# The order of one step on the tensor engine: values, scores, maximum products, against values, maximum products, scores

## The chip, the cores and the metric

One Trainium2 chip, one of its cores. The metric is the device time in microseconds (us) of one execution of the whole program. Before the change it is 2000.46 us, the median of three runs (1992.63 to 2002.98).

The engines are named as in the profile: PE (TensorE, matmuls), PEld (TensorE's weight loads), DVE (VectorE), ACT (ScalarE), POOL (GpSimd) and SP (SyncE, which issues DMAs).

## The reference, cut to what matters

One transformer block over 4096 tokens of 256 features, all in float32. The attention has 16 heads of 16 features.

```python
x = L0_attn_x                                  # (1, 4096, 256)
# attention of the normalised x
q, k, v = (proj(Wq, bq), proj(Wk, bk), proj(Wv, bv))
scores = jnp.einsum('bhqd,bhkd->bhqk', q, k) * scale
scores = jnp.where(causal[None, None], scores, jnp.float32(-100000.0))
attn = jax.nn.softmax(scores, axis=-1)
out = jnp.einsum('bhqk,bhkd->bhqd', attn, v)   # then @ Wo + bo
x = x + _layernorm(attn_out, axis=-1)
# feed-forward: relu(h @ W1 + b1) @ W2 + b2, inner width 1024
x = x + _layernorm(ffn_out, axis=-1)
```

## The kernel before, in words

The kernel has three stages: layer norm and the projections for q, k and v; the attention; then output projection, layer norms and feed-forward. The change lies in the attention, which takes some three quarters of the time.

**Units and steps.** A unit is a pair of heads (8 pairs) and a chunk of 512 queries (8 chunks), 64 in all. The chunks of a pair run upward in even pairs and downward in odd ones. A unit of chunk c has 4(c+1) steps, one for each block of 128 keys up to its own queries. This gives 1152 steps, each of which PE goes through in one written-out order.

**What a step holds.** It has up to three parts on PE.

- *Transposed scores*, `score_exp(s, h)` (matmul at L778), one for each head of the pair: keys on the partitions, up to 512 queries along the bank. They go to a ring of three banks. ACT takes the exponential of each (L617) and writes `prob`. A score's matmul waits until ACT has read what stood in its bank three scores before. In the last four steps of a unit the future queries are cut off, so the scores have 512, 384, 256 and 128 columns.
- *Maximum products*, `score_max(e, h)` (L798), again one for each head: queries on the partitions, up to 512 keys along the bank. They find the maximum of each query's scores for a unit that comes later, and so run some 20 to 39 entries ahead of the step. An entry `e` takes one of two slots of two banks each (`free_entry` waits for the slot), and DVE reduces both banks at once (`row_max`, L1053). Entries on the diagonal get two more small matmuls for each head that hide the future (`hide_future`, L789). Most steps have one entry, 19 early steps have two, 39 late ones none.
- *Values*, `values(q, half)` (L851): probabilities times v for two key blocks and two heads, eight matmul instructions for half of the queries. They belong to scores issued three or four steps earlier, wait for ACT's exponentials (and POOL's mask on the diagonal), and add into one bank that all steps of the unit share.

The two heads of a score or of a maximum product lie on partitions 0 to 63 and 64 to 127 of the array.

**What comes once in a unit.** The last quad of a unit has one half only, so the step after it has no values. In that step ACT first copies the accumulator (`copy_acc`, L623), ahead of that step's exponentials; the next unit's first values wait for this copy. Two steps later PE transposes the copied sums (`turn_sums`, L831) into a slot of the maxima's ring, for which it waits until DVE has reduced the entry before last. Elsewhere in a unit PE transposes the split maxima of a coming unit (`turn_shift`, L822); ACT copies them (L631) and SP sends them by DMA into the score operands.

**What sets the order.** Each engine has its instructions in a fixed order, and semaphores between the engines are counts that follow from it. The entries of a step come from `entries_at`, worked out ahead from due times. The loop that the change touches is the one over `s` in `block.tensor`.

Of the kernel before, what the change touches and what calls it, by code (L numbers as in the profile page):

```python
# [21 lines left out]
def sandwich_block_kernel(nc, x, Wq, bq, Wk, bk, Wv, bv, Wo, bo, W1, b1, W2, b2, out):  # L22
    fp32, bf16, fp32r = mybir.dt.float32, mybir.dt.bfloat16, mybir.dt.float32r
    ALU, ACT, AX = mybir.AluOpType, mybir.ActivationFunctionType, mybir.AxisListType

    P = 128
    _, S, D = x.shape
    F = W1.shape[1]
    H = 16
# [62 lines left out]
    def values_step(q, half):  # L92

        u, jq = QUADS[q]
        return 2 * (q + BEHIND) + (half if jq < 2 * UNITS[u][1] + 1 else 0)
# [22 lines left out]
    def exp_col(c, j):  # L118

        return max(0, j - TC * c) * P  # L120

    def max_cols(c, t, b):

        return CH if b < c else (t + 1) * P
# [6 lines left out]
    def halves(q):  # L131

        u, jq = QUADS[q]
        return [1] if jq == 2 * UNITS[u][1] + 1 else [0, 1]
# [14 lines left out]
    with ctx:  # L149
# [78 lines left out]
        def bank(n):  # L228
            return ps[:, n, :]
# [318 lines left out]
        def _(act):  # L548
# [59 lines left out]
            def high_weights(n):  # L608
                hi, _, w = W3_PIECES[n]
                nc.scalar.activation(hi, w, ACT.Copy).then_inc(w3_hi, 1)  # L610
# [87 lines left out]
        def _(pe):  # L698
# [68 lines left out]
            def score_exp(s, h):  # L767

                u, j = STEPS[s]
                p, c = UNITS[u]  # L770
                n, col = exp_slot[s] + h, exp_col(c, j)
                if j == 0 and h == 0:

                    pe.wait_ge(shift_in[u % 2], (u // 2 + 1) * 64)
                if n >= EXP_BANKS:
                    pe.wait_ge(score_read, n - EXP_BANKS + 1)
                row = h * HALF_P
                mm(bank(EXP_BANK + n % EXP_BANKS)[:, col:CH], ks[p % 2][row:row + AUG, j * P:(j + 1) * P],  # L778
                   qs[p % 2][row:row + AUG, c * CH + col:(c + 1) * CH], start=True, stop=True).then_inc(scores_filled, 1)

            def max_bank(e, h):
                return bank(2 * (entry_slot[e] % RING_SLOTS) + h)

            def hide_future(e, h):

                u, t, b = ENTRIES[e]
                at, row = t * P, h * HALF_P
                for rows in range(2):
                    last = mm(max_bank(e, h)[:, at:at + P], ident_rows[row:row + HALF_P, rows, :],  # L789
                              future_rows[row:row + HALF_P, rows, :], start=False, stop=(rows == 1))  # L790
                last.then_inc(ring_filled, 1)

            def score_max(e, h):

                u, t, b = ENTRIES[e]
                p, c = UNITS[u]
                i, cols, row = c * TC + t, max_cols(c, t, b), h * HALF_P
                last = mm(max_bank(e, h)[:, 0:cols], qs[p % 2][row:row + PROD, i * P:(i + 1) * P],  # L798
                          ks[p % 2][row:row + PROD, b * CH:b * CH + cols], start=True, stop=(b < c))
                if b < c:  # L800
                    last.then_inc(ring_filled, 1)
                else:
                    hide_future(e, h)

            def free_entry(e):

                u, t, b = ENTRIES[e]
                p, c = UNITS[u]
                if u % C == 0 and t == 0 and b == 0 and p:
                    pe.wait_ge(stack_in[p % 2], (1 + p // 2 * C) * STACK_DMAS * 16)  # L810
                if p == 0 and c == C - 2 and t == 0 and b == 0:
                    pe.wait_ge(stack_in[0], STACK_DMAS * 16)
                if entry_slot[e] >= RING_SLOTS:
                    pe.wait_ge(ring_read, entry_slot[e] - RING_SLOTS + 1)

            def turn_shift(u):

                n = shift_slot[u]
                pe.wait_ge(negm_split, 3 * u + 3)
                if n >= EXP_BANKS:  # L820
                    pe.wait_ge(score_read, n - EXP_BANKS + 1)
                tr(bank(EXP_BANK + n % EXP_BANKS)[0:4 * TC, 0:P], negm_parts[:, u % 2, :],  # L822
                   identf[:, :]).then_inc(scores_filled, 1)

            def turn_sums(u):

                r = sums_slot[u]
                pe.wait_ge(acc_copied, u + 1)
                pe.wait_ge(ring_read, r - RING_SLOTS + 1)
                for t in range(TC):  # L830
                    last = tr(bank(2 * (r % RING_SLOTS))[:, t * P:(t + 1) * P], acc_s[:, u % 2, t * P:(t + 1) * P],  # L831
                              identf[:, :])
                last.then_inc(ring_filled, 1)

            def values(q, half):

                u, jq = QUADS[q]
                p, c = UNITS[u]
                if jq == 0 and u:

                    pe.wait_ge(acc_copied, u)
                last_step = 2 * q + 1
                pe.wait_ge(score_read, exp_slot[last_step] + 2)
                if last_step in diagonals:

                    pe.wait_ge(mask_done, diagonals[last_step])
                for h in range(2):
                    for k in range(2):
                        group = 32 * (2 * h + k)
                        first, end = value_cols(c, jq, k, half)  # L850
                        last = mm(bank(ACC_BANK)[group:group + HD + 1, first:end], vh[:, 2 * jq + k, 2 * p + h, :],  # L851
                                  prob[:, q % QUADS_IN_RING, h, k, first:end], start=(jq == 0 and half == 0),
                                  stop=(jq == 2 * c + 1))
                last.then_inc(pv_done, 1)
# [7 lines left out]
            for s in range(-PROLOGUE, NS + TAIL):  # L862
                if s == 0:
                    pe.wait_ge(v_evacuated, 2 + 2 * C)
                q = s // 2 - BEHIND
                for half in halves(q) if 0 <= q < NQ else ():
                    if values_step(q, half) == s:
                        values(q, half)
                es = list(entries_at[s])
                scored = 0 <= s < NS  # L870
                if scored:
                    score_exp(s, 0)
                    score_exp(s, 1)
                for e in es:
                    free_entry(e)
                    score_max(e, 0)
                    score_max(e, 1)
                if s in sums_at:
                    turn_sums(sums_at[s])
                if s in shift_at:  # L880
                    turn_shift(shift_at[s])
# [290 lines left out]
```

## Time and profile before

| | before |
|---|---|
| median of three runs | 2000.46 us |
| the profiled execution, all of it | 1983.52 us |
| its span | 1981.8 us |
| PE busy | 1801.2 us, 91% |
| DVE busy | 1563.3 us, 79% |
| ACT busy | 1352.1 us, 68% |
| values on PE (L851), 8704 matmuls | 683.3 us |
| scores on PE (L778), 2304 matmuls | 609.4 us |
| maximum products on PE (L798), 2304 matmuls | 497.0 us |
| maxima on DVE (L1053), 1152 | 1287.6 us, 1136 ns each |
| exponentials on ACT (L617), 2304 | 1168.0 us, 561 ns each |
| mean granted clock of PE | 0.965 |

Busy times of matmuls overlap, since several run in the array at once, and their ends are modelled. The start of a weight load (PEld) is the surest mark of where PE stands, so distances between such starts are what one reads to time a step. An idle time that a row shows in square brackets is that of the row's engine just before it, with what ended it.

### The profile page before, as it was taken

To read this page: it belongs to the slowest core of one execution; us is meant where nothing else is said; L and a number is where in the kernel's file an instruction comes from. 1 tells how busy PE (TensorE), PEld (TensorE's weight loads), DVE (VectorE), ACT (ScalarE), POOL (GpSimd) and SP (SyncE) were. 2 spreads that over 40 slices of the span, in tenths; PEclk is the share of its full clock that TensorE was granted. 3 is DMA by queue.
4 is the path that set the end of the run, shared out by engine and by line. 5 is a ranking of instruction groups with operands and counts; after the bars stand their busy time and mean duration, and the time that the engine had idled before them with its cause. 6 is when DMAs were issued, how large, how long until landed. Compare 5 with 4: busy or idle time off the path is not lost.

```text
span 1981.8 us, 41600 instructions
## 1 busy us (share of the span) xinstructions
PE 1801.2 (91%) x16576; PEld 862.0 (43%) x16576; DVE 1563.3 (79%) x1891; ACT 1352.1 (68%) x2702; POOL 310.4 (16%) x631
## 2 busy tenths in 40 slices
PE   5930999999999999999999999999999999879997
PEld 5810333333433333334433333443333333468886
DVE  6640899998888999987899998878998676367764
ACT  3310677888777888887778888877887788634542
POOL 4200310000121000001210000112000001124533
PEclk9955999999999999999999999999999899989999
DMA  6741000010001001100010001001100200000000
GB/s 218 240 116 52 2 1 2 2 40 27 2 9 42 18 2 23 28 18 2 26 30 13 2 25 41 2 2 33 34 2 18 70 1 2 2 1 21 21 21 22
DMA packets 42119, 61.19 MB, mean 31 GB/s; under 512 B 7960, under 2 KB 23704, under 8 KB 41560
## 3 DMA queue, kind: packets, MB, share of 16 engines
q1 hardware_dynamic: 33304, 51.01, 8.5%
q10 hardware_dynamic: 8640, 7.74, 1.2%
q8 instruction: 123, 2.02, 0.4%
q14 instruction: 52, 0.43, 0.1%
HBM read 37.10 MB, written 20.97 MB: 29 GB/s over the span
## 4 chain that ended last, share of the span: by engine, by line
PE 76%; DVE 8%; ACT 6%; DMA 5%; SPq 3%; issue 2%; ACTq 0%; POOL 0%; DVEq 0%
PE ps L851 28%; PE ps L778 22%; PE ps L798 11%; DVE mx L1053 4%; ACT prob L617 4%; PE ps L915 3%; PE ps L933 3%; DMA qs<-shift 3%; PE ps L831 2%; DMA qk_parts<-parts 2%; PE ps L789 2%; ACT acc_s L623 2%; PE ps L718 1%; PE ps L901 1%; SPq L400 1%
## 5 line engine op out<-in xcount | busy, mean ns | idle before, releaser
L1053 DVE TENSOR_REDUCE mx<-ps 128x2 f32<-128x1024 f32 (+3 forms) x1152 | 1287.6, 1136 | 246.0 <-PE ps L798 151.5
L617 ACT ACTIVATE prob<-ps 128x512 f32<-128x512 f32 (+3 forms) x2304 | 1168.0, 561 | 376.5 <-PE ps L778 343.2
L851 PE MATMUL ps<-prob,vh 128*17 128x256 f32 x8704 | 683.3, 380 | 13.3 <-ACT acc_s L623 13.0
L778 PE MATMUL ps<-qs,ks 50*128 50x512 f32 (+3 forms) x2304 | 609.4, 477 | 71.4 <-DMA qs<-shift 49.1
L798 PE MATMUL ps<-ks,qs 48*128 48x512 f32 (+3 forms) x2304 | 497.0, 394 | 37.9 <-DVE parts L1009 30.6
L778 PEld LDWEIGHTS ps<-qs,ks 50*128 50x128 f32 x2304 | 247.8, 184 | 567.9 <-ACT prob L617 458.8
L851 PEld LDWEIGHTS ps<-prob,vh 128*17 128x17 f32 x8704 | 144.4, 95 | 320.1 <-ACT prob L617 165.5
L798 PEld LDWEIGHTS ps<-ks,qs 48*128 48x128 f32 x2304 | 241.9, 189 | 53.2 <-issue 31.0
L505 POOL TENSOR_SCALAR_AFFINE_SELECT prob<-prob 128x256 f32<-128x256 f32 x256 | 104.1, 406 | 557.8 <-ACT prob L617 556.5
L533 POOL TENSOR_TENSOR h_lo<-h_raw,h_hi 128x512 fp32r<-128x512 f32 x64 | 91.7, 1442 | 131.1 <-ACT h_hi L668 129.5
L485 POOL CAST negm_hi<-negm 128x8 fp32r<-128x8 f32 x64 | 12.1, 190 | 516.1 <-ACT prob L617 337.5
L512 POOL TENSOR_TENSOR attn_sb<-osum,rden 128x128 f32<-128x128 f32 x64 | 25.7, 402 | 380.8 <-DVE rden L1075 380.8
L789 PE MATMUL ps<-future_rows,ident_rows 64*128 64x128 bf16 x1024 | 81.8, 227 | 0.0
L661 ACT ACTIVATE std<-mv,eps_t 128x4 f32<-128x4 f32 x24 | 7.1, 296 | 89.0 <-DVE mv L985 89.0
L933 PE MATMUL ps<-w_hi,h_hi 128*128 128x256 f32 x256 | 63.7, 287 | 0.0
L933 PE MATMUL ps<-w_lo,h_hi 128*128 128x256 f32 x256 | 62.6, 282 | 0.0
L667 ACT ACTIVATE h_raw<-ps,b_t 128x512 f32<-128x512 f32 x64 | 44.1, 689 | 22.8 <-PE ps L915 19.3
L831 PE MATMUL ps<-identf,acc_s 128*128 128x128 f32 x256 | 41.7, 286 | 12.1 <-DVE mx L1053 10.2
L789 PEld LDWEIGHTS ps<-future_rows,ident_rows 64*128 64x128 bf16 x1024 | 34.2, 98 | 41.5 <-issue 34.1
L933 PEld LDWEIGHTS ps<-w_lo,h_hi 128*128 128x128 f32 x256 | 49.0, 191 | 0.1
L933 PEld LDWEIGHTS ps<-w_hi,h_hi 128*128 128x128 f32 x256 | 48.9, 191 | 0.1
L915 PE MATMUL ps<-xn2T_hi,w_hi 128*128 128x512 f32 x128 | 43.3, 419 | 3.0 <-ACT h_hi L668 1.5
(97 smaller groups left out, 1095.1 us busy)
## 6 DMA issues: line engine op xcount, KB each, us to landing
qk_parts<-parts SPq DMA_DIRECT2D x32, 512.0 KB, 4.3
qs<-qk_parts SPq DMA_DIRECT2D x98, 64.0 KB
ks<-qk_parts SPq DMA_DIRECT2D x98, 64.0 KB
x<-in_L_attn_x SPq DMA_DIRECT2D x8, 512.0 KB, 5.9
qs<-shift SPq DMA_DIRECT2D x256, 2.0 KB
x_sb<-in_L_attn_x ACTq DMA_DIRECT2D x8, 512.0 KB, 7.7
out_dram<-y SPq DMA_DIRECT2D x8, 512.0 KB, 2.9
qs<-qk_parts SPq DMA_DIRECT2D x96, 32.0 KB
```

The lines of the kernel that those rows point to most:

```text
L505: g.affine_select(out=block, in_=block, compare_op=ALU.is_ge, fill=0.0, base=0, pattern=[[0, 2], [1, P]], channel_multiplier=-1).then_inc( ...
L533: g.tensor_tensor(h_lo[:, f, :], h_raw[:, f % H_RAW, :], f32(h_hi[:, f, :]), ALU.subtract).then_inc(h_low, 1)
L617: nc.scalar.activation(prob[:, s // 2 % QUADS_IN_RING, h, s % 2, col:CH], bank(EXP_BANK + n % EXP_BANKS)[:, col:CH], ACT.Exp).then_inc(sco ...
L667: nc.scalar.activation(h_raw[:, f % H_RAW, :], bank(4 + f % 2), ACT.Relu, bias=b1_t[:, f:f + 1])
L778: mm(bank(EXP_BANK + n % EXP_BANKS)[:, col:CH], ks[p % 2][row:row + AUG, j * P:(j + 1) * P], qs[p % 2][row:row + AUG, c * CH + col:(c + 1) ...
L789: last = mm(max_bank(e, h)[:, at:at + P], ident_rows[row:row + HALF_P, rows, :], future_rows[row:row + HALF_P, rows, :], start=False, stop ...
L798: last = mm(max_bank(e, h)[:, 0:cols], qs[p % 2][row:row + PROD, i * P:(i + 1) * P], ks[p % 2][row:row + PROD, b * CH:b * CH + cols], star ...
L831: last = tr(bank(2 * (r % RING_SLOTS))[:, t * P:(t + 1) * P], acc_s[:, u % 2, t * P:(t + 1) * P], identf[:, :])
L851: last = mm(bank(ACC_BANK)[group:group + HD + 1, first:end], vh[:, 2 * jq + k, 2 * p + h, :], prob[:, q % QUADS_IN_RING, h, k, first:end], ...
L915: last = mm(bank(4 + f % 2), a[:, k, f * P:(f + 1) * P], b[:, k, :], start=(n == 0), stop=(n == len(passes) - 1))
L933: last = mm(bank(6 + h)[:, (t % 2) * D:(t % 2 + 1) * D], a[:, f, t * P:(t + 1) * P], b[:, f, :], start=(n == 0), stop=(n == len(passes) - 1))
L1053: v.tensor_reduce(mx[:, u % 2, :, t, b], ps[:, at:at + 2, 0:cols], axis=AX.X, op=ALU.max).then_inc(ring_read, 1)
```

## The change

PE's two blocks of a step change places: the maximum products of the step's entries, with their waits for a slot, now stand ahead of its two transposed scores. The other engines' orders, the counts that they wait for, the slots, the banks and all operands stay as they were.

```diff
                 es = list(entries_at[s])
                 scored = 0 <= s < NS
-                if scored:
-                    score_exp(s, 0)
-                    score_exp(s, 1)
                 for e in es:
                     free_entry(e)
                     score_max(e, 0)
                     score_max(e, 1)
+                if scored:
+                    score_exp(s, 0)
+                    score_exp(s, 1)
                 if s in sums_at:
                     turn_sums(sums_at[s])
                 if s in shift_at:
```

## Rows read from the trace of the kernel before

**Rows 1.** The page: busy time by engine, and the chain that ended last by line.
```profile
PE 1801.2 (91%) x16576; PEld 862.0 (43%) x16576; DVE 1563.3 (79%) x1891; ACT 1352.1 (68%) x2702; POOL 310.4 (16%) x631
...
PE ps L851 28%; PE ps L778 22%; PE ps L798 11%; DVE mx L1053 4%; ACT prob L617 4%; PE ps L915 3%; PE ps L933 3%; DMA qs<-shift 3%; PE ps L831 2%; DMA qk_parts<-parts 2%; PE ps L789 2%; ACT acc_s L623 2%; PE ps L718 1%; PE ps L901 1%; SPq L400 1%
```

**Rows 2.** Stretches: start and end, length, busy by engine, PEclk, DMA share, GB/s.
```profile
600.00:800.00 200.00, 194.58 (x1923) 75.14 (x1919) 182.79 (x176) 161.68 (x321) 17.19 (x51) 1.00 0.08 21
```

**Rows 3.** Timeline, an ordinary step: start, duration, engine, line, count [idle before <- releaser].
```profile
1045.34 6.11 DVE L1053 TENSOR_REDUCE mx<-ps 128x2 f32<-128x1024 f32 x5 [0.39 <-PE ps L798]
...
1046.42 0.13 PEld L851 LDWEIGHTS ps<-prob,vh 128*17 128x17 f32 x8 [0.37 <-issue]
...
1046.97 0.20 PEld L778 LDWEIGHTS ps<-qs,ks 50*128 50x128 f32 x2 [0.42 <-ACT prob L617]
...
1047.08 0.21 PEld L798 LDWEIGHTS ps<-ks,qs 48*128 48x128 f32 x2
...
1047.66 0.13 PEld L851 LDWEIGHTS ps<-prob,vh 128*17 128x17 f32 x8 [0.37 <-ACT prob L617]
```

**Rows 4.** Timeline, the turn from one unit to the next, just behind rows 3.
```profile
1048.21 0.19 PEld L778 LDWEIGHTS ps<-qs,ks 50*128 50x128 f32 x2 [0.42 <-ACT prob L617]
...
1048.80 1.08 ACT L617 ACTIVATE prob<-ps 128x512 f32<-128x512 f32 x2 [0.21 <-PE ps L778]
...
1049.77 0.61 ACT L623 ACTIVATE acc_s<-ps 128x512 f32<-128x512 f32 x1
...
1050.43 0.63 PE L851 MATMUL ps<-prob,vh 128*17 128x256 f32 x8 [0.24 <-ACT acc_s L623]
```

**Rows 5.** Timeline of PEld, a late step without maximum products.
```profile
1556.92 0.20 PEld L778 LDWEIGHTS ps<-qs,ks 50*128 50x128 f32 x2 [0.42 <-ACT prob L617]
1557.37 0.13 PEld L851 LDWEIGHTS ps<-prob,vh 128*17 128x17 f32 x8 [0.24 <-ACT prob L617]
```

**Rows 6.** Timeline, the steps up to the transposition of the sums.
```profile
1050.99 0.19 PEld L778 LDWEIGHTS ps<-qs,ks 50*128 50x128 f32 x2 [0.42 <-ACT prob L617]
...
1051.65 0.13 PEld L851 LDWEIGHTS ps<-prob,vh 128*17 128x17 f32 x8 [0.37 <-issue]
...
1051.79 2.27 DVE L1053 TENSOR_REDUCE mx<-ps 128x2 f32<-128x1024 f32 x2 [0.34 <-PE ps L798]
...
1053.13 0.42 PEld L831 LDWEIGHTS ps<-identf,acc_s 128*128 128x128 f32 x4 [0.27 <-issue]
...
1053.72 0.13 PEld L851 LDWEIGHTS ps<-prob,vh 128*17 128x17 f32 x8 [0.17 <-issue]
```

**Rows 7.** Timeline of PEld, a diagonal entry; then one whose next step is a turn.
```profile
1061.66 0.19 PEld L778 LDWEIGHTS ps<-qs,ks 50*128 50x128 f32 x2 [0.42 <-ACT prob L617]
...
1062.23 0.13 PEld L789 LDWEIGHTS ps<-future_rows,ident_rows 64*128 64x128 bf16 x4 [0.27 <-issue]
1062.46 0.13 PEld L851 LDWEIGHTS ps<-prob,vh 128*17 128x17 f32 x8
...
259.83 0.12 PEld L789 LDWEIGHTS ps<-future_rows,ident_rows 64*128 64x128 bf16 x4 [0.16 <-issue]
259.91 0.19 PEld L778 LDWEIGHTS ps<-qs,ks 50*128 50x128 f32 x1
```

**Rows 8.** The waits of the whole span: us in total, times, longest.
```profile
PEld ps L851 <- ACT acc_s L623: 36.9, 62, 0.7
...
PEld ps L798 <- DVE mx L1053: 20.8, 41, 1.1
...
PE ps L831 <- DVE mx L1053: 10.2, 36, 1.2
```

**Rows 9.** Timeline of PEld, the last step of a unit (scores of 128 columns).
```profile
997.57 0.19 PEld L778 LDWEIGHTS ps<-qs,ks 50*128 50x128 f32 x2 [0.42 <-ACT prob L617]
...
998.11 0.13 PEld L851 LDWEIGHTS ps<-prob,vh 128*17 128x17 f32 x8 [0.25 <-issue]
```

## The prediction, made before the changed kernel was run

> **What bounds the kernel now.** I read the page first, then the stretches, then single steps. The page gives PE 91% of the span and puts the values (L851), the scores (L778) and the maximum products (L798) at the head of the chain that ended last [rows 1]. The stretch view says where: in a 200 us piece of the attention PE is busy for 194.6 us, DVE for 182.8 and ACT for 161.7, at full clock [rows 2]. So three engines are nearly level and the sum has to be made from single steps. Below, V is the values of a step, S its two transposed scores, M its two maximum products, H the small matmuls that hide the future in a diagonal M, U the transposition of a unit's sums; a "load" is the start of a weight load.
>
> An ordinary step [rows 3]: V loads at 1046.42, S at 1046.97 (0.55 later), M at 1047.08, the next V at 1047.66. The step takes 1.24 us, every other one 1.22 (1050.43 to 1051.65, [rows 4, 6]). DVE's maxima run five in 6.11 us, 1.22 each and back to back: a product is there before DVE wants it. Where a step's neighbours are V, S, M, V, S, M without a break, the edit only turns V-S-M into V-M-S: the same three transitions, the same distance of 1.22 to 1.24 from one S to the next, the same distance from one M to the next. There it costs nothing. What counts is where the ring is broken: at the turn of a unit (no V), at the sums, and at H.
>
> **Part 1, the turn of a unit: S later by one M.** At a turn the step C has no V. The V after it waits for ACT's copy of the accumulator, and that copy stands on ACT behind the exponentials of step C-1. The rows [rows 4]: S of step C-1 loads at 1048.21, its exponentials start at 1048.80, the copy runs 1049.77 to 1050.38, and V loads at 1050.43, with 0.24 us of idle PE before it. So V follows S of step C-1 by 2.22 us, by a chain that holds no M. The waits list has 62 such waits, one for each turn [rows 8]. In the new order M stands between V of step C-1 and this S, so the whole chain starts later by one M; the M of step C, which stood behind S, does not help, since V still waits for the copy. How much is one M here? S and M together take 0.66 from load to the next V's load (1050.99 to 1051.65, [rows 6]); S alone, in a step without M, takes 0.45, 0.02 of it a wait [rows 5]. The second product therefore costs 0.23. Of the turns, counted along the trace, 42 have a whole M in step C-1 past the opening: 42 x 0.23 = 9.9 us. 12 have a short M with its H, 0.25 to 0.30 later (part 3's pieces): 3.5 us. Two have no M there. Six lie in the opening, where M waits for DVE (41 such waits, 20.8 us, [rows 8]) and half may be hidden: 0.6 us. Together +14.0 us. Ends: 0, if the idle 0.24 of PE there hid all of it (it doesn't, it is itself the wait for this chain), and 0.34 a turn, +20, if M's weights weren't loaded beside S. The 0.23 is nearest, being this pair's own.
>
> The weights of M load 0.11 after those of S, on the same rows of the array, while S's matmuls run for another 0.4 [rows 3]. The Trainium skill (TensorE: Matmul & The Clock Gate, "The mechanism" in Part 3) says that a weight load overlaps a running matmul only when its row group differs. The trace disagrees, and the measurement decides; by the page's rule M would cost 0.34 at a turn, this part 20 us and the whole 6 us more.
>
> **Part 2, the sums: a wait goes.** Two steps after the turn U waits for DVE's maximum of the step before, whose two banks it takes. The rows [rows 6]: V at 1051.65, DVE's two maxima from 1051.79 for 2.27 (the first 1.22, so to 1053.01), U's load at 1053.13, the next V at 1053.72. Step and U take 2.07. Without a wait U could load where V would, at 1051.65 + 1.22 = 1052.87: 0.26 late. DVE had idled 0.34 before this maximum until PE's product came. In the new order this M stands in front of S, so the product comes 0.23 sooner after its V and U's wait is all but gone. What is late next: the M two places on needs the following maximum, and where this one is a full 1.22 it comes 0.08 late. So 0.15 to 0.23, taken as 0.20, at 36 to 40 places (36 waits of 10.2 us in all stand in the list [rows 8]): -7.6 us. Ends 0 and -10.2.
>
> **Part 3, H: a load loses its cover.** Now S and M follow each other and M's load lies beside S. In the new order H stands between M and S. Rows [rows 7]: S at 1061.66, H at 1062.23, V at 1062.46, 0.80 in all. H follows the pair 0.57 after its start, 0.09 sooner than V would (0.66). After H, S can load 0.08 after H's first load (259.83 and 259.91, at a turn, the one place where S follows H now). New: M alone until H 0.43 - 0.09 = 0.34, H to S 0.08, S alone to V 0.43: 0.85, that is +0.05. Of the 256 diagonal entries (four in each of 64 units) 10 lie ahead of the first step, 21 in the opening, 9 in a turn's step, and 12 are counted in part 1; 204 x 0.05 = +10.2 us. Ends: 0 (the load hidden) and 0.11 each, one whole load, +22.
>
> **Part 4, small terms.** The last scores of a unit are 128 columns; S and M take 0.54 there [rows 9] where 0.66 less 384 of 512 columns of a 0.21 stream (0.16) would give 0.50: M's load isn't covered by so short an S. With M in front it is: 0.04 x 58 = -2.3 us. The opening and the first step, where S waits for its shift and M may now go ahead: about -1. The shift's transposition stays behind both pairs: 0. Nothing is added for DMAs; SyncE's waits follow the same counts. In the 39 steps without M nothing changes.
>
> Sum: 14.0 + 10.2 - 7.6 - 2.3 - 1 = +13.3 us. The profiled execution, 1981.8 us of span and 1983.5 in all, would become 1996.8. That execution is 17 us under the median shown, 2000.46, so the median should become 2013.8; I say 2013.
>
> **Rivals.** (a) The edit is only a turn of the ring and the breaks cancel: 0, 2000 us. For it: parts 1 and 3 on one side and 2 on the other are each near 10 us, and if H's load is hidden, and M at a turn half so, 7 - 7.6 - 3.3 is -4 us, near nothing. Against: the turn's chain holds no M in 62 of 62 places. (b) On the other side: DVE is the bound, and its product comes sooner after every turn. Place: the idle DVE before a maximum there (0.34, [rows 6]). It decides if, behind the turn, DVE's row of maxima and not V sets the pace; then 64 x 0.23 = 15 us are gained: 1985 us. Against: DVE idles there because PE waits for ACT, which this doesn't hasten. (c) S's load wants its bank free, by the exponential one step before, and in the new order it would go out beside M, 0.1 us ahead of its matmul. In every other step S's second load is already held 0.02 (1.24 against 1.22, [rows 3]). If in 540 steps 0.03 more shows, that is +16 on top: 2029 us. Against: M's stream leaves 0.1 of slack before a late load shows.
>
> **How the numbers follow.** Forecast 0.50 (its own range 2006 to 2022), (a) 0.27, (b) 0.08, (c) 0.15. A change under 0.5% (10 us) can't be told from none by this measurement. Slower by more: four fifths of the forecast and (c), 0.55. Within: (a) and the rest of the forecast, 0.37. Faster: (b), 0.08. The range 1998 to 2030 holds (a), the forecast and most of (c), and leaves (b) and the tail of (c) out; its ends answer to the low and high ends of parts 1 and 3.
>
> **What would show it.** V to V over a turn 3.00 instead of 2.77 (1047.66 to 1050.43), with V still 0.05 behind the copy. V to V over the sums 1.83 to 1.9 instead of 2.07, and U's waits for DVE gone. A full H step 1.40 instead of 1.35, an ordinary one unchanged at 1.22 to 1.24. I am wrong if the turn stays at 2.77, if ordinary steps change (then (c), or something unseen), or if DVE closes its gap behind a turn.

## The result, and the profile after

The changed kernel takes 2034.46 us, the median of three runs (2023.27 to 2040.54), against 2000.46 us before. The ratio of the runs is 1.0196, with a 95% interval of 1.0158 to 1.0235; the quotient of the two medians is 1.017. By the medians the kernel is slower by 34 us, where 13 were forecast. The direction was right; the size, and the top of the range (2030), were not. The profiled execution took 2040.54 us, with a span of 2038.8 us and a mean granted clock of 0.939 against 0.965. In the medians of the clock further below, runs over 1.5% above the quickest of their kernel are left out (two of e1, two of e4, one of e7).

The page of the kernel after: busy time, and the granted clock in 40 slices, each digit in tenths of full speed. Below them are the waits of PE (total us, times, longest).

```profile
PE 1860.8 (91%) x16576; PEld 938.7 (46%) x16576; DVE 1562.8 (77%) x1891; ACT 1353.4 (66%) x2702; POOL 311.3 (15%) x631
...
PEclk9955699999999999999899999999999799989999
...
PE ps L851 <- ACT acc_s L623: 28.1, 60, 0.5
...
PE ps L831 <- DVE mx L1053: 1.5, 2, 1.0
```

The same wait of the kernel before:

```profile
PE ps L851 <- ACT acc_s L623: 13.0, 57, 0.4
```

DVE and ACT work as long as before. PE's waits for the copied accumulator grew from 13.0 us to 28.1, and its waits for DVE ahead of the sums have all but gone (10.2 us before, [rows 8]). The slices alone would hardly make one look at the clock: against before they show a 6 for a 9 in the opening, one 8 for a 9 in the middle and a 7 for an 8 near the end.

**The turn of a unit.** Timeline of the kernel after, the unit turn that [rows 3, 4] show of before.

```profile
1083.75 0.13 PEld L851 LDWEIGHTS ps<-prob,vh 128*17 128x17 f32 x8 [0.24 <-issue]
...
1084.30 0.19 PEld L798 LDWEIGHTS ps<-ks,qs 48*128 48x128 f32 x2 [0.42 <-issue]
...
1084.40 0.27 PEld L778 LDWEIGHTS ps<-qs,ks 50*128 50x128 f32 x2
...
1085.13 1.09 ACT L617 ACTIVATE prob<-ps 128x512 f32<-128x512 f32 x2 [0.20 <-PE ps L778]
...
1086.10 0.60 ACT L623 ACTIVATE acc_s<-ps 128x512 f32<-128x512 f32 x1
...
1086.76 0.63 PE L851 MATMUL ps<-prob,vh 128*17 128x256 f32 x8 [0.49 <-ACT acc_s L623]
...
1087.88 2.27 DVE L1053 TENSOR_REDUCE mx<-ps 128x2 f32<-128x1024 f32 x2 [0.66 <-PE ps L798]
```

V to V over the turn is 1086.76 - 1083.75 = 3.01 us, where before it was 2.77 and 3.00 was forecast. The exponentials begin 1.38 behind V, where they began 1.14 behind it; the copy and V follow at the old distances. PE idles 0.49 us ahead of V instead of 0.24.

**A diagonal entry, and the sums.** Timeline of PEld in the kernel after; first a diagonal step, then the steps that answer to [rows 6].

```profile
1097.28 0.13 PEld L851 LDWEIGHTS ps<-prob,vh 128*17 128x17 f32 x8 [0.25 <-ACT prob L617]
1097.84 0.19 PEld L798 LDWEIGHTS ps<-ks,qs 48*128 48x128 f32 x2 [0.42 <-issue]
1098.17 0.12 PEld L789 LDWEIGHTS ps<-future_rows,ident_rows 64*128 64x128 bf16 x4
1098.24 0.20 PEld L778 LDWEIGHTS ps<-qs,ks 50*128 50x128 f32 x2
1098.68 0.13 PEld L851 LDWEIGHTS ps<-prob,vh 128*17 128x17 f32 x8 [0.24 <-ACT prob L617]
...
1087.98 0.13 PEld L851 LDWEIGHTS ps<-prob,vh 128*17 128x17 f32 x8 [0.37 <-issue]
...
1089.32 0.42 PEld L831 LDWEIGHTS ps<-identf,acc_s 128*128 128x128 f32 x4 [0.24 <-issue]
1089.91 0.13 PEld L851 LDWEIGHTS ps<-prob,vh 128*17 128x17 f32 x8 [0.17 <-issue]
```

H follows M by 0.33, S follows H by 0.07, V follows S by 0.44: 0.84 in all where S, M and H took 0.80 [rows 7]. The step with the sums takes 1089.91 - 1087.98 = 1.93 us here, where H comes after M; before, with the same H, it was 2.07 [rows 6]. Over the 49 such steps of the middle of the attention (steps 104 to 1008) the median is 1.83 against 2.07.

**The clock.** Stretches of the kernel after around a turn at 587 to 590 us (start and end, length, busy by engine, then the granted clock), and PE's timeline there.

```profile
560.00:590.00 30.00, 28.64 (x284) 12.29 (x282) 24.91 (x27) 22.27 (x49) 4.65 (x15) 1.00 0.01 2
590.00:600.00 10.00, 9.85 (x80) 3.97 (x80) 6.06 (x8) 4.37 (x12) 2.01 (x5) 0.66 0.00 0
600.00:640.00 40.00, 37.47 (x362) 16.81 (x354) 35.54 (x40) 28.55 (x66) 9.59 (x28) 1.00 0.11 31
```

```profile
587.14 0.62 PE L851 MATMUL ps<-prob,vh 128*17 128x256 f32 x8
587.69 0.50 PE L798 MATMUL ps<-ks,qs 48*128 48x512 f32 x2
588.02 0.40 PE L778 MATMUL ps<-qs,ks 50*128 50x512 f32 x2
588.26 0.40 PE L798 MATMUL ps<-ks,qs 48*128 48x512 f32 x2
588.50 0.40 PE L778 MATMUL ps<-qs,ks 50*128 50x512 f32 x1
589.17 0.50 PE L778 MATMUL ps<-qs,ks 50*128 50x512 f32 x1 [0.27 <-ACT prob L617]
590.15 0.63 PE L851 MATMUL ps<-prob,vh 128*17 128x256 f32 x8 [0.48 <-ACT acc_s L623]
590.70 0.39 PE L798 MATMUL ps<-ks,qs 48*128 48x256 f32 x2
590.93 0.35 PE L789 MATMUL ps<-future_rows,ident_rows 64*128 64x128 bf16 x4
591.02 0.78 PE L778 MATMUL ps<-qs,ks 50*128 50x512 f32 x2
591.74 1.05 PE L851 MATMUL ps<-prob,vh 128*17 128x256 f32 x8
592.72 0.79 PE L798 MATMUL ps<-ks,qs 48*128 48x512 f32 x2
593.32 0.52 PE L778 MATMUL ps<-qs,ks 50*128 50x384 f32 x2
593.76 1.12 PE L831 MATMUL ps<-identf,acc_s 128*128 128x128 f32 x4
```

PE rests 0.27 and 0.48 us at this turn, goes on for 0.9 us, and then the granted clock falls from 2.4 to 1.2 GHz for 6.8 us (0.66 of full speed on average over these 10 us): V takes 1.05 instead of 0.63, the sums' transposition 1.12 instead of 0.65. Before, the clock stayed at 1.00 from 260 us until 1537 us, where the loading of the residual holds PE for 6 us. Now it falls in eight places ahead of that loading (which comes at 1581 us in this kernel), for 3.4 to 10.2 us each, and every one begins within about 1 us of the end of a turn's rest.

To split the 34 us I laid the distances V to V of the two profiled executions beside each other, step by step. The 994 steps that lie away from any half-clock stretch of either differ by +11.5 us in sum. The 93 near one differ by +43.6: 22.9 at the eight falls of the middle, 10.6 in the opening and 10.2 in the last 150 steps. The 10.6 of the opening can't be laid to the late turns alone: e3 below, which isn't slower, has 10.1 there. And that profiled execution of before, at 1983.5, was among the quickest of its kernel (19 runs of before beside the first experiments: 1986 to 2007 us, clock 0.950 to 0.965). So of the 34 us between the medians some 12 are the order's own, and about 22 are the clock's. A second way agrees: over 61 runs of before, 0.001 of mean granted clock goes with 1.3 to 1.4 us, and the median clock of the three runs after is 0.942 where before has 0.956 to 0.960, which makes 18 to 25 us.

### The profile page after: what moved, and what is told of

Read it like the earlier page. It is cut to its first block, busy times and chain, and to the rows that moved or that the text cites. A ratio compares the mean times of both kernels' runs of the same rounds, so it can differ in the third digit from the quotient of the medians.

```text
span 2038.8 us, 41600 instructions
## 1 busy us (share of the span) xinstructions
PE 1860.8 (91%) x16576; PEld 938.7 (46%) x16576; DVE 1562.8 (77%) x1891; ACT 1353.4 (66%) x2702; POOL 311.3 (15%) x631
## 4 chain that ended last, share of the span: by engine, by line
PE 81%; ACT 5%; DVE 4%; DMA 4%; SPq 3%; issue 1%; ACTq 0%; POOL 0%; DVEq 0%
PE ps L851 29%; PE ps L798 21%; PE ps L778 14%; PE ps L915 4%; PE ps L933 4%; ACT prob L617 3%; DVE mx L1053 2%; DMA qs<-shift 2%; PE ps L831 2%; DMA qk_parts<-parts 2%; PE ps L789 2%; ACT acc_s L623 2%; PE ps L718 1%; PE ps L901 1%; SPq L362 1%
## 5 line engine op out<-in xcount | busy, mean ns | idle before, releaser
L851 PE MATMUL ps<-prob,vh 128*17 128x256 f32 x8704 | 702.1, 390 | 28.8 <-ACT acc_s L623 28.1
L798 PE MATMUL ps<-ks,qs 48*128 48x512 f32 (+3 forms) x2304 | 569.3, 490 | 41.3 <-DVE parts L1009 30.4
L778 PE MATMUL ps<-qs,ks 50*128 50x512 f32 (+3 forms) x2304 | 529.1, 414 | 60.6 <-DMA qs<-shift 44.0
L798 PEld LDWEIGHTS ps<-ks,qs 48*128 48x128 f32 x2304 | 223.8, 189 | 524.0 <-issue 357.3
L778 PEld LDWEIGHTS ps<-qs,ks 50*128 50x128 f32 x2304 | 310.3, 192 | 118.5 <-ACT prob L617 57.1
L831 PE MATMUL ps<-identf,acc_s 128*128 128x128 f32 x256 | 46.8, 311 | 2.4 <-DVE mx L1053 1.5
L915 PE MATMUL ps<-xn2T_hi,w_hi 128*128 128x512 f32 x128 | 43.6, 422 | 3.0 <-ACT h_hi L668 1.5
L1072 DVE TENSOR_REDUCE osum<-ps 128x136 f32<-128x272 f32 x64 | 27.8, 434 | 22.6 <-PE ps L831 22.1
```

The source lines that it names most:

```text
L915: last = mm(bank(4 + f % 2), a[:, k, f * P:(f + 1) * P], b[:, k, :], start=(n == 0), stop=(n == len(passes) - 1))
```

## The experiments

In all of them the loop of PE is written with one word for each step, V for `values`, S for the two `score_exp`, M for `free_entry` and the two `score_max`. `copy_at` holds the turns (the steps without V), so `s + 1 in copy_at` is the step ahead of a turn and `s - 1 in copy_at` the one behind it; `sums_at` and `shift_at` hold the steps with the transposition of the sums and of the shift. Where a ratio is given it is to runs of the kernel before on the same chip. "Clean steps" are those of the step-by-step comparison away from half-clock stretches.

My theory was that PE's longer rest at the turn lets the clock fall. The rivals were chance (another chip, another minute), and the new order itself, whose weight loads overlap more (PEld busy 938.7 us against 862.0 [rows 1]).

**e1, the changed kernel again.** No edit.

> The changed kernel once more, beside the others. Its steps in clean stretches add 11.5 us to those of before (994 of 1087 step distances), the 93 around stretches at the half clock add 43.6. Theory (the clock falls because PE rests longer at the turn of a unit): 2020 to 2045 us, at least six stretches at 1.2 GHz inside the attention, each beginning within 5 us behind a turn's rest. Rival (a chance of that one chip or minute): about 2012 us, the clock as before, 0.965.

Measured: ratio 1.0212 (1.0114 to 1.0311), profiled at 2017.23 us, clock 0.955; clean steps +12.2 us; three falls in the middle, each at the end of a turn's rest. The slowdown is no chance of one chip. But its size varies: the four runs are 2017, 2024, 2053 and 2056 us, and the two quicker ones alone lie 19 and 26 us above before's median of 1998.31, 12 of which are the steps'. The number of falls varies too: three here against eight, where at least six were expected.

**e2, only the turn's chain made later.**

```diff
+order = "VMS" if s + 1 in copy_at else "VSM"
```

> The old order (values, scores, products) in all steps but the one ahead of a unit's turn, which has the new one. Only the turn's chain is made later. Theory: turn 3.00 us in place of 2.77, +13 us of structure, PE's rest before the values after a turn near 0.5 us, and the clock falls behind turns as in the changed kernel: +25 to +45 us in all, mean clock under 0.955. Rival (the clock falls because the new order packs weight loads and matmuls more densely in every step, or by H's exposed loads): +13 us alone, clock 0.96 or more.

Measured: ratio 1.0157 (1.0116 to 1.0198), median 2026.43 against 1998.31 us; clean steps +13.5. The profiled execution has three falls in the middle, all behind turns. PE's timeline of e2 at the same unit turn:

```profile
1065.58 0.62 PE L851 MATMUL ps<-prob,vh 128*17 128x256 f32 x8
1066.13 0.50 PE L798 MATMUL ps<-ks,qs 48*128 48x512 f32 x2
1066.47 0.62 PE L778 MATMUL ps<-qs,ks 50*128 50x512 f32 x3
1067.61 0.50 PE L778 MATMUL ps<-qs,ks 50*128 50x512 f32 x1 [0.51 <-ACT prob L617]
1067.61 0.73 PE L798 MATMUL ps<-ks,qs 48*128 48x512 f32 x2
1068.59 0.63 PE L851 MATMUL ps<-prob,vh 128*17 128x256 f32 x8 [0.24 <-ACT acc_s L623]
```

The turn is 3.01 us and the rest 0.51 + 0.24. With the old order in every step but 60-odd, 28 us are lost, twice what the steps explain: the order's density isn't needed for it. The mean clock of the six runs has a median of 0.950, under 0.955 as expected; the profiled execution's is 0.958. Part 1 of the prediction is confirmed alone (+14.0 forecast, +13.5 measured).

**e3, all but the turn's chain.**

```diff
+order = "VSM" if s + 1 in copy_at else "VMS"
```

> The new order in all steps but the one ahead of a turn, which keeps the old one. The turn's chain is as early as before, H's exposed loads (+10) and the sums' shorter wait (-8 to -10) and the short scores (-2) remain. Theory: -5 to +5 us against before, no half clock behind turns, mean clock 0.96 or more. Rival (density of the new order lowers the clock): +25 us or more, clock under 0.955.

Measured: ratio 0.9997 (0.9971 to 1.0023), median 1995.27 us, clean steps -0.2, clocks of 0.952 to 0.960 in ten runs. One fall in the middle of the profiled execution, at one of the three turns of the middle that are long in every kernel (3.05 us, with a rest of 0.66). With e2 this places the whole loss in one step of each unit.

**e4, the rest filled with useful work.**

```diff
+order = "MVS" if s - 1 in copy_at else "VMS"
```

> The new order everywhere, but in the step behind the turn the products stand ahead of the values that wait for the copied accumulator (products, values, scores). The late chain stays: values 3.0 us after those before the turn. Its rest on PE is filled with one pair of products. Theory: the clock no longer falls behind turns, and the step behind the turn is 0.23 to 0.34 shorter: -5 to +5 us against before, clock 0.96 or more. Rival (the clock falls for another reason): about +20 us, clock near 0.94.

Measured: ratio 1.0045 (1.0011 to 1.0078), clean steps +0.8. Turns still 3.01, the step behind them 0.99 instead of 1.23. Most of the loss is gone, but not all: 9 us remain in the median with 1 in the steps, the clock is 0.952 in the median where 0.96 was expected, and the profiled execution has one long fall in the middle, at a pair of short turns (chunk 0) where M waits for its slot. This experiment saves work time and fills the rest at once, so it can't tell the two apart; hence e5.

**e5, the rest filled with useless work.** The products of the entry of the step behind the turn run once in the rest (D), and again at their own place, over the same banks.

```diff
+for e in list(entries_at[s])[:1]:
+    free_entry(e)
+    ...               # mm of both heads, start=True, stop=True, no semaphore
+order = "DVMS" if s - 1 in copy_at else "VMS"
```

> The changed kernel, with one more pair of maximum products ahead of the values behind each turn: the products of that step's entry, issued once in PE's rest and again at their place, so no work is saved and the late chain stays. Theory (rest at the turn lowers the clock): turn still 3.0 us, clean steps +11 to +14 against before, but at most two half-clock stretches between the opening and the last 130 steps: +10 to +18 us. Rival (the clock falls for the order in every step): +30 us as for the changed kernel.

Measured: ratio 1.0099 (1.0068 to 1.0130), median 2013.17 against 1996.43 us, clean steps +16.7 us, and no fall from 267 to 1553 us, where the residual is loaded. PE's timeline of e5 at the turn; L883 is the useless pair:

```profile
1060.06 0.62 PE L851 MATMUL ps<-prob,vh 128*17 128x256 f32 x8
1060.61 0.50 PE L798 MATMUL ps<-ks,qs 48*128 48x512 f32 x2
1060.95 0.40 PE L778 MATMUL ps<-qs,ks 50*128 50x512 f32 x2
1061.23 0.49 PE L798 MATMUL ps<-ks,qs 48*128 48x512 f32 x2
1061.57 1.02 PE L778 MATMUL ps<-qs,ks 50*128 50x512 f32 x2
1062.46 0.50 PE L883 MATMUL ps<-ks,qs 48*128 48x512 f32 x2
1063.07 0.63 PE L851 MATMUL ps<-prob,vh 128*17 128x256 f32 x8
```

The turn is as late as in the changed kernel (3.01), nothing is saved, 116 matmuls are added, and yet the kernel is 17 to 20 us faster than the changed one. What remains is what the steps cost, and that is 4 to 5 us more than in the changed kernel. The median clock of the nine runs is 0.958, that of before beside them 0.959. With e2 and e3 this is the experiment that ties the clock's part to PE's rest at the turn and not to its lateness.

**The rests and the falls together.** From the profiled executions I summed the time in which no matmul runs between the V ahead of a turn and the V behind it, leaving out the first two turns and the long one at the loading of the residual. The table has the median over the turns, the falls of the clock in the middle (at the 51 turns from step 60 to step 980, all ahead of the residual's loading), and the mean granted clock: its median over the runs, and in brackets that of the runs of before beside them.

| kernel | rest at a turn, us | half-clock stretches in the middle | clock of the runs | ratio |
|---|---|---|---|---|
| before | 0.51 | 0 | 0.956, 0.959, 0.960 | 1 |
| after | 0.62 | 8 | 0.942 | 1.0196 |
| e1, after again | 0.62 | 3 | 0.952 (0.956) | 1.0212 |
| e2, turn only | 0.76 | 3 | 0.950 (0.956) | 1.0157 |
| e3, all but the turn | 0.48 | 1 | 0.957 (0.956) | 0.9997 |
| e4, useful work | 0.36 | 1 | 0.952 (0.956) | 1.0045 |
| e5, useless work | 0.40 | 0 | 0.958 (0.959) | 1.0099 |
| e6, below | 0.38 | 2 | 0.951 (0.959) | 1.0020 |
| e7, below | 0.38 | 0 | 0.951 (0.959) | 1.0094 |
| e8, below | 0.51 | 0 | 0.963 (0.960) | 0.9935 |
| e9, below | 0.51 | 1 | 0.957 (0.960) | 0.9922 |

In after, e1, e2 and e3 the 15 turns of the middle at which the clock fell had rests of 0.60 to 1.04 us; but 41 of the 51 turns of after's middle had rests of 0.6 us or more, and 33 of them no fall. Over all eleven profiled executions, 389 turns of the middle had a rest under 0.6 us and none of them a fall; 172 had 0.6 us or more, and 19 of these a fall, which are all the falls of the middle. The rest goes with the falls and doesn't decide each of them alone. The Trainium skill (TensorE: Matmul & The Clock Gate, "A second HAM failure mode: psum-queue depth-cycling") tells of a kernel whose short idle times between groups of matmuls made the clock swing, at a cost in throughput. The traces here agree, with rests of 0.6 to 1.04 us on an engine that is busy 91% of the span.

The median rest isn't the whole account. In e4, e6 and e7 useful products stand in the rest, the median rest is shorter than before's, and yet the clock of the runs is 0.004 to 0.008 lower, about 5 to 11 us by the 1.3 to 1.4 us of before's runs. The profiled executions place little of it in the middle: in e6, 150 us at the half clock lie ahead of step 60 (106 before), where its turns rest up to 1.30 us, since the products wait there for DVE to free their slot, now ahead of the values. In e7 and e9 a stretch of 27 us follows a late turn (step 1143) that rests 0.47 us, which it does before too, without a fall. What decides the clock in the opening and the last steps wasn't tested.

**e6 and e7, an attempt on top of the old order.** Since M could run in PE's idle 0.24 before V, I put it there in the old order, with (e6) and without (e7) the new order in the step of the sums.

```diff
+order = "MVS" if s - 1 in copy_at else "VMS" if s in sums_at else "VSM"   # e6
+order = "MVS" if s - 1 in copy_at else "VSM"                              # e7
```

> Values, scores, products in ordinary steps and ahead of a turn, as before; products, values, scores in the step behind a turn; values, products, scores in the step of the sums. Theory: turn 2.77 us, the step behind it 1.0 in place of 1.23, the sums' step 1.83 in place of 2.07, PE's rest at the turn 0.3: about 20 us under before. Rival (DVE or the scores' banks take over behind the turn): the gain of one step comes back in the next, 0 to -8 us.

> The old order but for the step behind a turn, where the products stand ahead of the values (products, values, scores). Theory: turn 2.77, step behind it about 1.0, and the sums' wait for DVE goes too, since its product comes 0.5 us sooner: 12 to 20 us under before. Rival (the second score then waits for its bank, 1.24 us behind the last step's first): 8 us or less.

Measured: e6 1.0020 (0.9990 to 1.0050), clean steps -9.4; e7 1.0094 (1.0061 to 1.0127), clean steps +7.7. Both miss their theory, in the steps and in the clock (table above). The timeline of e7 at the turn shows why:

```profile
1058.13 0.13 PEld L851 LDWEIGHTS ps<-prob,vh 128*17 128x17 f32 x8 [0.36 <-ACT prob L617]
...
1060.25 0.60 ACT L623 ACTIVATE acc_s<-ps 128x512 f32<-128x512 f32 x1
...
1060.76 0.19 PEld L798 LDWEIGHTS ps<-ks,qs 48*128 48x128 f32 x2 [0.54 <-DVE mx L1060]
...
1061.20 0.13 PEld L851 LDWEIGHTS ps<-prob,vh 128*17 128x17 f32 x8 [0.25 <-issue]
```

The copy ends at 1060.85, but M, now ahead of V, waits for DVE to free its slot until 1060.76, and V comes 0.35 us behind the copy instead of 0.05: the turn takes 3.07 us. A wait of PE for ACT had only been replaced by a longer one for DVE, and in e7 the turn's 0.30 came back only in part: the step behind takes 0.99 instead of 1.23, the sums' step 2.07 as before. I had looked at what the products would gain there and not at their own wait.

**e8, the one good term alone.** The order is new only where it takes the sums' wait away.

```diff
+order = "VMS" if s - 1 in copy_at or s in sums_at else "VSM"
```

> The old order, but values, products, scores in the two steps that lead to the sums' transposition (the one behind the turn and the one of the sums). The turn's chain and PE's rest there stay as before. Theory (the sums' wait for DVE goes with the product that comes 0.23 us sooner, and nothing else moves): turn 2.77, sums' step 1.83 in place of 2.07, clean steps -8 us, clock as before: 6 to 10 us under before. Rival (the step behind pays it back): 0 to -3 us.

Measured: ratio 0.9935 (0.9913 to 0.9957), median 1980.92 against 1994.87 us, clean steps -8.5. It beats both kernels. The timeline of PEld in e8, steps that answer to [rows 6], and its waits:

```profile
1051.11 0.13 PEld L851 LDWEIGHTS ps<-prob,vh 128*17 128x17 f32 x8 [0.37 <-issue]
...
1052.45 0.42 PEld L831 LDWEIGHTS ps<-identf,acc_s 128*128 128x128 f32 x4 [0.24 <-issue]
1053.04 0.13 PEld L851 LDWEIGHTS ps<-prob,vh 128*17 128x17 f32 x8 [0.17 <-issue]
...
PE ps L831 <- DVE mx L1060: 2.4, 4, 1.0
...
PE ps L851 <- ACT acc_s L623: 13.0, 57, 0.4
```

The sums' step takes 1.93 with an H, its median is 1.83; the waits for DVE fell from 36 to 4, and the wait at the turn is that of before. The medians lie 14 us apart where the steps explain 8.5; the clock, 0.963 against 0.960 in the median, is worth some 3 more, and the remainder isn't accounted for.

**e9, and the step behind the shift.**

```diff
+order = "VMS" if s - 1 in copy_at or s in sums_at or s - 1 in shift_at else "VSM"
```

> As e8, and the step behind each shift's transposition also goes values, products, scores: there the second score waits 0.3 us for its bank in the old order, and in the new one the products run in that wait. Theory: that step and the next together 0.06 us shorter than before (0.24 less of waiting, 0.18 of it returned by the next step's second score): 3 us less than e8. Rival (all of it returned): the same as e8.

Measured: ratio 0.9922 (0.9892 to 0.9952), median 1981.79 us, clean steps -14.8. The step behind a shift's transposition takes 1.28 instead of 1.51, and of the 0.24 about 0.10 returns in the next (1.32 for 1.22), where 0.18 was expected. In its steps it is 6 us better than e8, twice what was expected; in the time the two can't be told apart.

## Why the prediction was wrong, step by step

The median moved the way that was forecast, by more than twice the forecast. The steps account for the forecast part, and the clock, on which the prediction has no term, for the rest.

- **Part 1, the turn.** Right in mechanism and size: 3.01 us for 3.00 forecast, V still 0.05 behind the copy, +13.5 us in e2 for +14.0 (whose first term, 42 x 0.23, is 9.7 and not 9.9). By the rule of the Trainium skill (TensorE: Matmul & The Clock Gate, "The mechanism") that the prediction weighed, a turn would have grown by 0.34; the 0.24 measured speaks against it. It agrees with what the same section says a few lines above, that a load into the background weight buffer is also pulled ahead of running matmuls.
- **Part 2, the sums.** Right: 1.83 for 1.83 in the median, the waits gone, -8.5 us in e8 for -7.6.
- **Part 3, H.** Right: a step with a diagonal entry has a median of 1.35 where before it had 1.29 (even steps), +0.055 where +0.05 was forecast.
- **Part 4.** The last step of a unit takes 1.05 for 1.10, as forecast, and ordinary steps are as they were (1.22 and 1.24). One small term missed: the shift's transposition was put at nothing, but its step has a median of 1.51 for 1.43, and the step behind it gives back 0.03; by the means of the two steps this is +0.04 for a unit, about 2 us in all.
- **The sum.** +13.3 us forecast, +11.5 and +12.2 in the clean steps of the two executions; the steps left out hold the turns behind which the clock fell, 2 us more at 0.24 each in the first.
- **The step that failed: "so the median should become 2013.8".** It took the granted clock of the profiled execution before, 0.965, over unchanged. The first paragraph noted the full clock of one stretch, and no part asked what a change of PE's rests does to it. Part 1 even worked out that PE would idle longer ahead of V at each turn, and priced that rest only as lateness. The falls of the clock were worth about 22 us of the 34, more than the whole sum. In the two quicker runs of e1 they were worth only 7 and 14 us, so the size of that part varies from execution to execution. None of the rivals held it: (c) gave nearly the right time, 2029 us, for a reason that ordinary steps refute.
- **Rivals.** (a), the ring that cancels, falls: the parts are all there and don't cancel. (b), DVE as the bound, falls: DVE's idle ahead of its maxima behind the turn grew (0.66 us for 0.34), it didn't close. (c) falls: odd steps 1.24 as before.

## What to carry to other kernels

Where an engine goes round a ring of three jobs, a new order may cost nothing in the ring, as here, and what it costs lies at the breaks: find the places where one job is missing or a fourth steps in, and follow there which wait ends last. A rest of PE isn't only the time it lasts: on a kernel that keeps PE nearly always busy, as this one does, ask of each edit whether it lengthens a rest, since the clock may fall behind it. And when an order helps in one kind of step and hurts in another, use it only where it helps (e8).

## What the hardware showed that I had not expected

- Rests that sum to 0.6 to 1.04 us at a unit's turn were followed in 19 of 172 cases by 3.4 to 23.9 us at 1.2 GHz, and shorter ones in none of 389; a fall of 6.8 us cost about 2.8 us. Before has three of the longer rests in its middle and no fall, after has 41 and eight. Why one turn of 0.62 us brings a fall and the next doesn't stays open.
- 116 matmuls whose result is thrown away made the changed kernel faster by about 1%, by the ratios 1.0099 and 1.0196 or 1.0212.
- A pair of products in front of the scores delays them by 0.24 us and not by the 0.33 that lies between a pair's first load and the load of H behind it (1097.84 and 1098.17). The scores' weights load 0.10 us behind those of the products (1084.30 and 1084.40), on the same rows of the array, while the products stream.
